# Decoder layer with differential attention: rotated rows are transposed in full precision, split after the transpose, and stacked in 24 transfers where there were 8

## The edit

The rotated rows `rot_c` are no longer split before the transposes. TensorE transposes them once in fp32: four blocks for an item of queries instead of eight, two for keys instead of four. ScalarE then copies the bank into the high part (its high-part copy of `rot_c`, and one of the two query bank copies, are gone), and VectorE, two steps after the projection, subtracts the high part from the bank to give the low part; GpSimd's subtraction is gone. Because the parts now lie in other rows of `q_tr` and `k_tr`, a stack is put together by 24 transfers (64 KB each for a half of queries, 32 KB each for a sequence's keys) instead of 8; the bytes are the same. Apart from that, in cross attention the score by key is issued ahead of the score by query in each round.

```diff
@@ -365,12 +365,12 @@
             item_out(n, 0)
             item_out(n, 1)
             for br in range(2):
-                for hb in range(2):
-                    src = 64 * hb + PART * br
-                    sp.dma_start(k_st[64 * br:64 * br + HD, n % 2, hb:GROUPS:2, :].bitcast(F32),
-                                 k_tr[src:src + HD, :, :].bitcast(F32)).then_inc(k_stacked[n % 2], 16)
-                    sp.dma_start(k_st[64 * br + HD:64 * br + HD + PART, n % 2, hb:GROUPS:2, :].bitcast(F32),
-                                 k_tr[src:src + PART, :, :].bitcast(F32)).then_inc(k_stacked[n % 2], 16)
+                for hb in range(4):
+                    src = PART * hb + HD * br
+                    for part, of in enumerate((0, 0, 1)):
+                        row = 64 * br + HD * part
+                        sp.dma_start(k_st[row:row + HD, n % 2, hb:GROUPS:4, :].bitcast(F32),
+                                     k_tr[src:src + HD, 2 * of:2 * of + 2, :].bitcast(F32)).then_inc(k_stacked[n % 2], 16)
 
         def stack_queries(h):
 
...
@@ -378,13 +378,12 @@
             item_out(n, 2 + 2 * half)
             item_out(n, 3 + 2 * half)
             for br in range(2):
-                row = 64 * br
-                for hb in range(2):
-                    src = 64 * hb + PART * br
-                    sp.dma_start(q_st[row:row + PART, h % SLOTS, hb:HALF_H:2, :].bitcast(F32),
-                                 q_tr[src:src + PART, :, :].bitcast(F32)).then_inc(q_stacked[h % SLOTS], 16)
-                    sp.dma_start(q_st[row + PART:row + PART + HD, h % SLOTS, hb:HALF_H:2, :].bitcast(F32),
-                                 q_tr[src:src + HD, :, :].bitcast(F32)).then_inc(q_stacked[h % SLOTS], 16)
+                for hb in range(4):
+                    src = PART * hb + HD * br
+                    for part, of in enumerate((0, 1, 0)):
+                        row = 64 * br + HD * part
+                        sp.dma_start(q_st[row:row + HD, h % SLOTS, hb:HALF_H:4, :].bitcast(F32),
+                                     q_tr[src:src + HD, 4 * of:4 * of + 4, :].bitcast(F32)).then_inc(q_stacked[h % SLOTS], 16)
 
         def store(b, t):
             slot, u = PLACE["out", b, t]
...
@@ -462,16 +461,7 @@
             pool.wait_ge(m_free[slot], u + 2)
             g.tensor_tensor(rot_c[:, i % 2, 0:w], rot_c[:, i % 2, 0:w], rot_s[:, 0:w], ALU.add).then_inc(rope_done, 1)
 
-        def lo_part(n, i):
-
-            h = 16 if ITEMS[i][0] == "k" else 32
-            pool.wait_ge(tok_hi, index(n, i) + 1)
-            src = rot_c[:, i % 2, 0:h * HD].rearrange("p (n d) -> p n d", d=HD)
-            g.tensor_tensor(tok[:, i % 2, 0:h, 1, :], src, tok[:, i % 2, 0:h, 0, :], ALU.subtract).then_inc(tok_lo, 1)
-
         def step(j, q):
-            if item_in(*slot_before(j, q)):
-                lo_part(*item_in(*slot_before(j, q)))
             if turn_in(j, q) is not None:
                 add_branches(turn_in(j, q))
             if item_in(j, q):
...
@@ -511,32 +501,21 @@
             act.wait_ge(t_full[slot], u + 1)
             a.copy(flat(tr_hi[:, 2 * k:2 * k + 2, :]), t_ps[slot][:]).then_inc(split_hi, 1)
 
-        def hi_part(n, i):
-
-            h = 16 if ITEMS[i][0] == "k" else 32
-            act.wait_ge(rope_done, index(n, i) + 1)
-            if last_bank(n, i) is not None:
-                slot, u = last_bank(n, i)
-                act.wait_ge(t_full[slot], u + 1)
-            src = rot_c[:, i % 2, 0:h * HD].rearrange("p (n d) -> p n d", d=HD)
-            a.copy(tok[:, i % 2, 0:h, 0, :].bitcast(F32R), src).then_inc(tok_hi, 1)
-
         def item_out(n, i):
 
             what, t = ITEMS[i]
             if what == "k":
                 if n:
-                    act.wait_ge(k_stacked[(n - 1) % 2], ((n - 1) // 2 + 1) * 128 + 32)
-                to = [k_tr[:, :, t * P:t * P + P]]
+                    act.wait_ge(k_stacked[(n - 1) % 2], ((n - 1) // 2 + 1) * 384 + 32)
+                dst = k_tr[:, 0:2, t * P:t * P + P]
             else:
                 h = 2 * n + what
                 if h:
-                    act.wait_ge(q_stacked[(h - 1) % SLOTS], ((h - 1) // SLOTS + 1) * 128)
-                to = [q_tr[:, 4 * k:4 * k + 4, t * P:t * P + P] for k in range(2)]
-            for k, dst in enumerate(to):
-                slot, u = PLACE["item", n, i, k]
-                act.wait_ge(t_full[slot], u + 1)
-                a.copy(dst, t_ps[slot][:].rearrange("p (c q) -> p c q", q=P)).then_inc(t_free[slot], 1)
+                    act.wait_ge(q_stacked[(h - 1) % SLOTS], ((h - 1) // SLOTS + 1) * 384)
+                dst = q_tr[:, 0:4, t * P:t * P + P]
+            slot, u = PLACE["item", n, i, 0]
+            act.wait_ge(t_full[slot], u + 1)
+            a.copy(dst, t_ps[slot][:, 0:P * dst.shape[1]].rearrange("p (c q) -> p c q", q=P)).then_inc(item_hi, 1)
 
         def max_out(h):
 
...
@@ -654,8 +631,9 @@
             dve.wait_ge(m_full[slot], u + 1)
             if what == "k":
                 v.tensor_copy(v_sb[:, n % SLOTS, t, :, 0:HD], m_ps[slot][:, 256:384].rearrange("p (g d) -> p g d", d=HD))
-            if index(n, i) >= 2:
-                dve.wait_ge(tok_lo, index(n, i) - 1)
+            if last_bank(n, i) is not None:
+                of, u = last_bank(n, i)
+                dve.wait_ge(t_full[of], u + 1)
             if index(n, i) >= 1:
                 dve.wait_ge(rope_done, index(n, i))
             h = 2 * (GROUPS if what == "k" else HALF_H)
...
@@ -669,6 +647,16 @@
             v.tensor_tensor(by_cos, src, table(0, 0, HD), ALU.mult)
             v.tensor_tensor(by_sin[:, :, 0:8], src[:, :, 8:16], table(1, 0, 8), ALU.mult)
             v.tensor_tensor(by_sin[:, :, 8:16], src[:, :, 0:8], table(1, 8, 16), ALU.mult).then_inc(m_free[slot], 1)
+
+        def item_lo(n, i):
+
+            what, t = ITEMS[i]
+            slot, _ = PLACE["item", n, i, 0]
+            hi, lo = (k_tr[:, c:c + 2, t * P:t * P + P] for c in (0, 2)) if what == "k" else (
+                q_tr[:, c:c + 4, t * P:t * P + P] for c in (0, 4))
+            dve.wait_ge(item_hi, index(n, i) + 1)
+            v.tensor_tensor(lo, t_ps[slot][:, 0:P * hi.shape[1]].rearrange("p (c q) -> p c q", q=P), hi.bitcast(F32),
+                            ALU.subtract).then_inc(t_free[slot], 1)
 
         def maxima(scores):
 
...
@@ -736,6 +724,8 @@
         def step(j, q):
             b, scores = batch_out(j), scores_in(j, q)
             before = slot_before(j, q)
+            if item_in(*slot_before(*before)):
+                item_lo(*item_in(*slot_before(*before)))
             if rows_turned(*before):
                 n, k = rows_turned(*before)
                 split("x", n, k, splits("x", n))
...
@@ -809,10 +799,10 @@
 
         def turn_item(n, i):
 
-            pe.wait_ge(tok_lo, index(n, i) + 1)
+            pe.wait_ge(rope_done, index(n, i) + 1)
             for k in range(banks(i)):
-                transposes(("item", n, i, k), [tok[:, i % 2, 4 * c:4 * c + 4, :, :].rearrange("p h a d -> p (h a d)")
-                                               for c in range(4 * k, 4 * k + 4)])
+                blocks = 2 if ITEMS[i][0] == "k" else 4
+                transposes(("item", n, i, k), [rot_c[:, i % 2, c * P:c * P + P] for c in range(blocks)])
 
         def key_banks(g, g2):
 
...
@@ -853,9 +843,9 @@
             half, par, s = h % 2, h // 2 % 2, h % SLOTS
             gi, r = divmod(k, 3)
             if k == 0:
-                pe.wait_ge(q_stacked[s], (h // SLOTS + 1) * 128)
+                pe.wait_ge(q_stacked[s], (h // SLOTS + 1) * 384)
                 if half == 0:
-                    pe.wait_ge(k_stacked[par], (h // 4 + 1) * 128 + 32)
+                    pe.wait_ge(k_stacked[par], (h // 4 + 1) * 384 + 32)
             banks_ = [PLACE["score", h, k, br] for br in range(2)]
             for slot, u in banks_:
                 pe.wait_ge(m_free[slot], u + 1)
...
@@ -1554,10 +1544,10 @@
         def step(b, q):
             g, scores = quad_after(b, q), scores_in(b, q)
             for j in range(4):
+                if g is not None:
+                    score_by_key(g, j)
                 if scores:
                     score_by_query(*scores[j])
-                if g is not None:
-                    score_by_key(g, j)
             if q == 5 and live(b + 1):
                 turn_max(b + 1)
             if live(b):
...
```

More of the change, by code:

```diff
@@ L224, in differential_attention @@
     split_hi = sem("split_hi")
-    rope_done, tok_hi, tok_lo = sem("rope_done"), sem("tok_hi"), sem("tok_lo")
+    rope_done, item_hi = sem("rope_done"), sem("item_hi")
     q_stacked = [sem(f"q_stacked{i}") for i in range(SLOTS)]
@@ L287, in banks @@
     def banks(i):
-        return 1 if ITEMS[i][0] == "k" else 2
+        return 1
     def uses(j, q, t, m):
@@ L570, in step @@
                 exponentials(g, (0, 1))
-            if item_in(*slot_before(j, q)):
-                hi_part(*item_in(*slot_before(j, q)))
             if g is not None:
```

(16 more changed lines are left out.)

## The program it belongs to

```python
# x: 16 sequences x 256 positions x 512. One decoder layer:
x = x + diff_attention(layernorm(x), wq, wk, wv, wo, lambdas)
x = x + cross_attention(layernorm(x), ctx, ctx)
x = x + moe_ffn(layernorm(x), ...)

# differential attention; 32 heads of 16, 8 key groups, two branches
q1, q2 = split(h @ wq.T);  k1, k2 = split(h @ wk.T);  v = h @ wv.T
q1, k1, q2, k2 = (apply_rope(t, cos, sin) for t in (q1, k1, q2, k2))
s1 = q1 @ k1.T * scale + causal        # per head
s2 = q2 @ k2.T * scale + causal
attn = (softmax(s1) - lam_full * softmax(s2)) @ v * (1 - LAMBDA_INIT)
return attn @ wo.T
```

## The kernel as it stood

| | before |
|---|---|
| time, median of 3 | 3198.44 us |
| profiled execution | 3201.6 us, span 3199.8 us |
| granted TensorE clock, mean | 0.973 |
| PE busy, whole span | 3020.5 us (94%) |
| DVE / ACT / POOL busy, whole span | 2136.0 / 1626.0 / 737.4 us |
| 300 to 600 us (differential attention): PE, DVE, ACT, POOL busy | 286.69, 235.56, 167.63, 72.49 us of 300 |
| same window: DMA share | 0.46 |

### Its profile

How to read it: one execution, slowest core, us unless ns; L and a number is a source line. 1 busy time by engine, 2 the same in 40 slices (tenths; PEclk the granted TensorE clock), 3 DMA queues, 4 the chain that set the end, 5 groups by cost and what they waited for, 6 DMA issues and landing times. The chain is left out here.

```text
span 3199.8 us, 54077 instructions
## 1 busy us (share of the span) xinstructions
PE 3020.5 (94%) x19362; PEld 2114.6 (66%) x19362; DVE 2136.0 (67%) x4977; ACT 1626.0 (51%) x2781; POOL 737.4 (23%) x852
## 2 busy tenths in 40 slices
PE   4899999999999988999999977999999999999999
PEld 3566666656666654444444426888999999888887
DVE  4777777777777775788888835444666666555543
ACT  2455555555555554466666643334666666433332
POOL 2222222222222221344444321540000000111100
PEclk8899999999999998899999988999999999999999
DMA  4344444544455334577777626973666666766532
GB/s 117 82 92 96 96 102 103 108 91 96 97 106 111 69 79 121 154 214 217 219 208 220 175 96 239 318 268 125 243 247 243 237 239 237 280 223 223 196 126 78
DMA packets 283686, 527.16 MB, mean 165 GB/s; under 512 B 35086, under 2 KB 158734, under 8 KB 278302
## 3 DMA queue, kind: packets, MB, share of 16 engines
q1 hardware_dynamic: 259246, 377.01, 42.6%
q0 software_dynamic: 24176, 146.69, 13.0%
HBM read 294.82 MB, written 130.55 MB: 133 GB/s over the span
## 5 line engine op out<-in xcount | busy, mean ns | idle before, releaser
L556 ACT ACTIVATE d_probs<-d_e 128x512 f32<-128x512 f32 x768 | 417.3, 596 | 419.6 <-PE d_e L845 277.4
L2117 DVE TENSOR_TENSOR f_w_lo<-f_raw,f_w_hi 128x1536 fp32r<-128x1536 f32 (+1 forms) x205 | 349.9, 1707 | 268.9 <-ACT f_w_hi L2063 268.8
L690 DVE CUSTOM_DVE_ANT_0 d_m<-d_m,d_mask_w 128x256 f32<-128x256 f32 x1024 | 402.5, 454 | 72.2 <-PE d_m L868 70.7
L1306 ACT ACTIVATE c_probs<-d_e 128x512 f32<-128x512 f32 x512 | 281.6, 608 | 206.5 <-PE d_e L1495 206.1
L1395 DVE TENSOR_REDUCE c_mx<-d_m 128x1 f32<-128x512 f32 x512 | 320.5, 674 | 80.1 <-PE d_m L1485 79.8
L2310 PE MATMUL f_bank<-f_xh,f_w_hi 128*128 128x512 f32 (+2 forms) x1640 | 341.5, 330 | 22.5 <-DVE f_w_lo L2117 20.0
L2063 ACT CAST f_w_hi<-f_raw 128x1536 fp32r<-128x1536 f32 (+1 forms) x205 | 295.5, 1441 | 122.8 <-PE f_bank L2328 113.2
L2310 PE MATMUL f_bank<-f_xh,f_w_lo 128*128 128x512 f32 (+2 forms) x1640 | 338.7, 329 | 0.0
L2310 PE MATMUL f_bank<-f_xl,f_w_hi 128*128 128x512 f32 (+2 forms) x1640 | 338.0, 328 | 0.0
L2310 PEld LDWEIGHTS f_bank<-f_xh,f_w_hi 128*128 128x128 f32 (+1 forms) x1640 | 263.1, 184 | 56.7 <-issue 22.9
L2310 PEld LDWEIGHTS f_bank<-f_xh,f_w_lo 128*128 128x128 f32 (+1 forms) x1640 | 259.0, 185 | 27.7
(11 more groups left out here) (198 smaller groups left out, 5143.1 us busy)
## 6 DMA issues: line engine op xcount, KB each, us to landing
f_raw<-weights_in SPq DMA_DIRECT2D x88, 768.0 KB, 5.1
d_q_st<-d_q_tr SPq DMA_DIRECT2D x128, 256.0 KB, 5.4
x_sorted_scratch<-d_mask_w SPq DMA_DIRECT2D x78, 256.0 KB, 4.4
f_rows_in<-x_sorted_scratch SPq DMA_DIRECT2D x78, 256.0 KB, 3.0
y_sorted_scratch<-f_acc SPq DMA_DIRECT2D x78, 256.0 KB, 2.5
d_x_sb<-x_in SPq DMA_DIRECT2D x64, 256.0 KB, 4.4
d_q_st<-d_q_tr SPq DMA_DIRECT2D x128, 128.0 KB, 5.1
c_k_st<-c_kh SPq DMA_DIRECT2D x128, 128.0 KB, 3.2
```

The source lines that it names most:

```text
L556: a.activation(probs[:, g % PSLOTS, gi, :], e_ps[e % 2][:], ACT.Exp, scale=HD ** -0.5).then_inc(e_free[e % 2], 1)
L690: ins = v.tensor_tensor_reduce(half, half, mask_w[:], 1.0, LOWEST, ALU.add, ALU.max, mx[:, h % 2, br, first + a, t:t + 1])
L1306: a.activation(probs[g % PSLOTS][:, j, :], e_ps[e % 2][:], ACT.Exp, scale=XROWS ** -0.5).then_inc(e_free[e % 2], 1)
L2117: v.tensor_tensor(w_of(w_lo, u), raw_of(u), w_of(w_hi, u).bitcast(F32), ALU.subtract).then_inc(w_lo_done, 1)
```

## Measured

Run time went up by 5.5%.

| | before | after |
|---|---|---|
| time, median | 3200.91 us (4 runs) | 3376.8 us (4 runs, 3371.5 to 3381.1) |
| ratio, 95% interval | | 1.0548 [1.0529, 1.0567] |
| span of the profiled execution | 3199.8 us | 3369.7 us |
| granted TensorE clock, mean | 0.973 | 0.943 |
| PE busy, whole span | 3020.5 us | 3018.6 us |

A forecast was written before the change was run, and what follows sets the result against it. TensorE was taken to bound differential attention (busy 287 of 300 us). Per sequence 11.5 us waiting less about 3.5 us saved gave 8 us, 120 us over 15; 3198 + 120 = 3318, shaded to 3310 us, range 3230 to 3385.

The forecast's parts named there:

- The queue: SyncE, where a sequence begins: 16 issues become 48 at 0.65 us, 31.2 us, plus some 3.5 us to land.
- The wait: Differential attention, once per sequence: slack ends about 10 us too early, ScalarE and then TensorE stand still some 11.5 us.
- The other half of a sequence: SyncE's queue when queries alone are stacked: 24 issues or 15.6 us, which fits.
- The price of the transposes: TensorE loses 20 of 40 item transposes per sequence at 0.273 us: 5.5 us per sequence, 87 us for 16.
- What the saving returned behind the wait: Per sequence about 3.5 us of the 5.5 us saved is gained, since savings inside the wait return nothing.
- The swap of scores: Cross attention, where TensorE is full: the changed order of scores counted as zero.

## Review

### Why the prediction was right, and which of its terms was not

**The main cause.** The kernel is 176 us slower (3200.9 to 3376.8 us) because 48 instead of 16 stacking transfers go out, one behind the other, on the queue of SyncE where a sequence begins. An issue takes about 0.67 us for 32 KB as for 64 KB, so the last query transfer is issued 32 us after the first key transfer and lands 2 us later, while ScalarE and TensorE want it after 23 to 25 us. With the changed transposes kept and the old 8 transfers put back the kernel took 3158.9 us; with the old transposes kept and 24 transfers put in it took 3399.8 us. The loss sits in the transfers: 200 to 218 us of it, less 41 us that the transposes give. The forecast of 3310 us had the way and the mechanism right and was 67 us too low; the measured time lies near the upper end of its range (3385 us).

**The queue: right.** The prediction counted issues, not bytes. It put 48 issues at 31.2 us and the landing 34.6 us behind the first issue. The trace has 32.4 us and 34.5 us; the issues took a little longer and the last landing came sooner (2 us after the last issue ended, where 3.5 us were put), so the closeness of the sum is in part luck. That it is the serial queue and not the transfers themselves was shown by having GpSimd issue the keys' 24: the same number and size of transfers, the keys' in fewer packets, took 3241.2 us. That it is a matter of slack was shown by 24 transfers for the queries and 8 for the keys, over the old transposes: ScalarE waited 2.8 us per sequence and the kernel took 3262.6 us, where an equal price per added transfer would have made 3333 us. The bytes moved stayed (527.16 and 527.19 MB); the packets under 512 B grew by 12288, which is 16 for each of the 768 added transfers, and all other packets stayed as many. Counting issues alone has a limit in the same traces: the old query transfers of 128 and 256 KB went out 1.00 us apart on average, the new ones of 64 KB 0.67 us, so 24 for 8 cost twice the time and not three times.

The Trainium skill, Perfetto Trace Analysis, "What 'DMA-bound' means", lists the issuing engine's sequencer as a limit of its own, seen as a track of solid DMA slices that stand for descriptor generation and not for moving data. By that rule the trace agrees: 48 slices in 32.4 us without a gap, with landings 2.5 us after issue. The remedy that the Trainium skill gives there is large descriptors; in this case the data packets before and after are alike, and the number of transfers made the difference.

**The wait: right, with the delay somewhat too large.** The prediction put the wait of both engines at 11.5 us, from the moment at which ScalarE had copied over `q_tr` in the kernel before. TensorE's wait in the trace is 11.60 us (181.9 us in 16 waits), ScalarE's 13.08 us. But the two numbers are not the same thing. The new scores (the first scores that read the new stack) are only 9.4 us later than before the change (34.17 for 24.74 us behind the first key issue). TensorE is not held behind ScalarE, as both are released by the same landing, and it reaches the wait 2.0 us earlier: with 8 transfers, where nothing waits, the scores come at 22.75 us. So the agreement of 11.5 with 11.60 is in part luck.

**The other half of a sequence: right.** It stacks queries alone, 24 issues in 16.6 us, and no wait for them appears: one long wait per sequence, 16 in all.

**The price of the transposes: the term that was mis-sized.** The prediction took 0.273 us, the duration in the rows, for what a transpose occupies: 5.5 us per sequence, 87 us in all. Transposes overlap. A run of eight holds TensorE for 1.02 us, 0.128 us each, so halving them frees 320 x 0.128 = 41 us. With the transposes changed and the transfers left at 8 the gain was 41 us, which holds all other parts of the change too. Doing every item transpose twice cost 51 us for 640, 0.080 us each, by which 320 would be worth 26 us; how the 41 us are shared out is open. The Trainium skill, TensorE: Matmul & The Clock Gate, "Part 4: PE-mode transpose", gives about 275 ns for a transpose in a kernel (of bf16). The duration in this trace agrees, with fp32; as a price of one among many the measurement decides, 0.128 us or less.

**What the saving returned behind the wait: wrong in sign.** The prediction kept 3.5 us of the saving per sequence, outside the wait. Behind the wait, from the new scores to the next first key issue, a sequence grew from 49.0 to 50.1 us; without the wait, with the same transposes and 8 transfers, it was 48.2 us. All of the difference arises in the first two steps behind the wait. Means over sequences, from the new scores to the next two groups of value matmuls (`d_o<-d_probs,d_v_sb`), are 2.9 and 11.3 us without the wait, 3.9 and 13.2 us with it, and from there on the two kernels run at the same distance. So per sequence the change cost 9.4 us of lateness plus 1.1 us behind it, 10.5 us, 168 us for 16; the forecast had 8 us per sequence for 15 sequences, and was then shaded by 8 us.

**The clock behind the wait: a term that was left out.** The granted clock falls to 0.5, the lower of its two levels, while TensorE stands still in the wait, and stays there for 6 to 9 us behind it. Over 11 sequences (the third to the thirteenth) it is 0.64 as a mean of the first 10 us, for 0.92 before the change. This costs time. Inside the kernel before, six sequences have 1.00 in these 10 us and take 48.4 us from the new scores to the next key issue; five have 0.83 and take 49.6 to 49.9 us, with eight value matmuls at 1.93 us instead of 1.07. With 8 transfers it is 47.6 to 47.9 us at 1.00 and 49.1 to 49.4 us at 0.83, and in the changed kernel 49.5 us at 0.71 up to 50.8 us at 0.56. Filler matmuls in the wait brought the 10 us behind it to 0.71 only, and the kernel took 3375.4 us, no less, so what a restored clock would give was not measured.

A part of the 1.9 us that the rest of a sequence has more with the wait than without it (50.1 for 48.2) is not the clock. Three of the sequences with filler have 0.83 and still take 0.6 us more than those without a wait at 0.83 (means 49.8 and 49.2 us). That leaves about 1.3 us per sequence, an estimate, for the clock. For the other part a chain can be read, though no run isolates it: ScalarE has first to copy the held item, VectorE's subtraction of the low part waits for that copy, and the negated maxima `d_nm` come behind it on VectorE.

```profile
727.93 0.69 DVE L658 TENSOR_TENSOR d_q_tr<-d_t,d_q_tr 128x512 fp32r<-128x512 f32 x1 [12.61 <-ACT d_q_tr L518]
729.64 0.47 PE L770 MATMUL d_t<-d_idf,d_nm 128*128 128x128 f32 x1 [0.74 <-DVE d_nm L691]
```

TensorE goes on with `d_nm` 2.30 us behind the new scores here, and 1.84 us behind them in the run with 8 transfers.

**Cross attention.** The swap of scores was counted as zero, and the stretch took 651.1 us for 652.1.

### What to carry to other kernels

Before splitting transfers, count the issues on the queue between the moment the source is ready and the moment the result is wanted: here 0.67 us each, whatever the size from 32 to 64 KB. What passes the slack is lost, and here the stretch behind the wait became 1.9 us longer as well. Splitting a layout by finer rows can save an engine's work (41 us here) and pay for it several times over on a queue that has no busy share in any table. Price a short TensorE operation by the distance between starts in a run of them, not by its duration. Before saying what a lower clock costs, look at the granted clock of every sequence and not of one: the same kernel holds sequences at both clocks.

### What the hardware showed that was not expected

- The granted clock also dips in the kernel before the change, which has no long wait: in five of 11 sequences it is 0.83 for the 10 us behind the new scores, and each of these sequences is 1.2 to 1.6 us longer than the others.
- 40 filler matmuls (9.38 us) in a wait of about 11 us kept the clock at 1.00 in the wait but not behind it, where TensorE had short gaps again: 0.66 in eight of 11 sequences and 0.83 in three.
- GpSimd issued the 32 KB key transfers at 0.50 us apiece (8 in 3.99 us), SyncE at 0.67 us (24 in 16.22 us).
- PE busy over the whole span stayed (3020.5 and 3018.6 us) though 320 transposes were gone, because matmuls in the stretches at the lower clock take longer: the scores by query went from 298 to 311 ns and the value matmuls from 635 to 660 ns in the whole run. In differential attention alone it was 1127.6 and 1125.0 us, at a mean clock of 0.97 and 0.89. Busy time was no sign of what was saved.
